# A decoder layer on one core: the last batch's residuals added in PSUM, second norms read from PSUM, another order of the tail

**Profile.** How to read it: one execution, slowest core, us unless ns; L and a number is a source line. 1 busy time by engine, 2 the same in 40 slices (tenths; PEclk the granted TensorE clock), 3 DMA queues, 4 the chain that set the end, 5 groups by cost and what they waited for, 6 DMA issues and landing times.

```text
span 260.1 us, 3530 instructions
## 1 busy us (share of the span) xinstructions
PE 187.4 (72%) x1052; PEld 100.6 (39%) x1054; DVE 194.6 (75%) x602; ACT 144.8 (56%) x247; POOL 82.0 (32%) x112
## 2 busy tenths in 40 slices
PE   7877899769986998999797767366999401106980
PEld 2343135325633545465265243344443100002970
DVE  5698976974699777965811794987487999898992
ACT  2643545845674566476542010075889993996244
POOL 5002002340127423632670400171001599200083
PEclk9995569997999999999977756555899955555896
DMA  3806410270006300000000003000000000000014
GB/s 83 266 21 142 144 38 24 66 193 2 3 27 138 101 4 1 7 0 4 0 0 0 0 0 79 18 9 0 0 0 1 3 0 0 0 0 1 0 40 121
DMA packets 7363, 9.99 MB, mean 38 GB/s; under 512 B 1017, under 2 KB 5197, under 8 KB 7057
## 3 DMA queue, kind: packets, MB, share of 16 engines
q1 hardware_dynamic: 7089, 9.70, 13.9%
q10 hardware_dynamic: 256, 0.08, 0.2%
HBM read 7.45 MB, written 2.24 MB: 37 GB/s over the span
## 4 chain that ended last, share of the span: by engine, by line
PE 47%; DVE 31%; issue 11%; DMA 4%; POOL 3%; ACT 3%; SPq 1%; ACTq 0%; POOLq 0%; DVEq 0%
PE ps L1174 7%; PE ps L1381 6%; PE ps L1196 6%; PE ps L1393 4%; DVE masked L773 4%; DVE early_q L1057 3%; PE ps L1152 3%; DVE stats L790 3%; DVE amax L1052 2%; PE ps L1209 2%; PE ps L1220 2%; PE ps L1263 2%; DVE early_x L1078 2%; PE ps L1267 2%; PE ps L1131 2%
## 5 line engine op out<-in xcount | busy, mean ns | idle before, releaser
L773 DVE CUSTOM_DVE_ANT_0 masked<-ps,maskf 128x128 bf16<-128x128 f32 (+3 forms) x128 | 57.0, 487 | 18.3 <-PE ps L1196 17.8
L554 ACT ACTIVATE early_p<-ps 128x384 f32<-128x384 f32 (+1 forms) x96 | 47.6, 527 | 30.9 <-PE ps L1152 16.7
L1196 PE MATMUL ps<-kstack,early_q 96*128 96x128 bf16 (+3 forms) x128 | 34.9, 333 | 11.1 <-DVE mpos L773 8.2
L507 POOL TENSOR_SCALAR_AFFINE_SELECT early_p<-early_p 128x512 f32<-128x512 f32 (+1 forms) x24 | 18.9, 791 | 60.2 <-ACT early_p L554 60.2
L1365 PE MATMUL ps<-ident,amax 128*128 128x128 f32 x10 | 3.6, 455 | 30.3 <-DVE amax L1017 30.3
L473 POOL TENSOR_SCALAR veps<-mv 128x4 f32<-128x4 f32 x12 | 4.6, 380 | 65.4 <-DVE mv L793 65.2
L1174 PE MATMUL ps<-early_p,vaug 128*32 128x512 f32 (+3 forms) x256 | 23.8, 470 | 1.4 <-POOL early_p L507 1.4
L1152 PE MATMUL ps<-early_q,kstack 99*128 99x512 bf16 (+1 forms) x64 | 23.6, 387 | 0.2 <-ACT early_q L646 0.2
L1381 PE MATMUL ps<-early_z,wT 128*128 128x512 f32 x48 | 22.5, 623 | 1.6 <-ACT early_p L711 1.5
L1196 PEld LDWEIGHTS ps<-kstack,early_q 96*128 96x128 bf16 x128 | 11.6, 105 | 30.3 <-DVE mpos L773 21.3
L537 POOL TENSOR_TENSOR early_p<-early_p,x1b 128x512 f32<-128x512 f32 x6 | 9.7, 1644 | 26.6 <-DVE amax L1052 26.6
(11 more groups left out here) (186 smaller groups left out, 434.9 us busy)
## 6 DMA issues: line engine op xcount, KB each, us to landing
early_q<-q_parts SPq DMA_DIRECT2D x18, 128.0 KB, 3.8
q_parts<-q SPq DMA_DIRECT2D x9, 128.0 KB, 1.7
early_xT<-in_xT_dram SPq DMA_DIRECT2D x4, 256.0 KB, 3.5
out_dram<-early_z SPq DMA_DIRECT2D x4, 256.0 KB, 2.3
wraw<-in_ffn_dram SPq DMA_DIRECT2D x1, 576.0 KB, 3.8
early_x<-in_dft_dram SPq DMA_DIRECT2D x2, 256.0 KB, 5.9
early_x<-in_idft_dram SPq DMA_DIRECT2D x1, 512.0 KB, 4.1
shift<-wrapped_weights SPq DMA_DIRECT2D x1, 480.0 KB, 3.7
```

The lines of the kernel that those rows point to most:

```text
L507: g.affine_select(out=v, in_=v, compare_op=ALU.is_ge, fill=0.0, base=0, pattern=pattern, channel_multiplier=-1).then_inc(probs_ready, 1)
L554: s.activation(probs[:, n % RING, 0:w], ps[:, n % AHEAD, 0:w], ACT.Exp, scale=SCALE).then_inc(exp_done, 1)
L773: ins = v.tensor_tensor_reduce(masked[m % 2][:, j * w:(j + 1) * w], ps[:, 3 + m % 2, j * w:(j + 1) * w], maskf[:, T - w:T], 1.0, LOWEST, A ...
L1196: last = mm(o, qstack[b % 3][0:NS, h0 + h, P * t:P * (t + 1)], kstack[b % 3][0:NS, 0:w], start=True, stop=True)
```

**Old kernel.**

| | before |
|---|---|
| median of 3 runs | 260.0 us (259.55 to 260.29) |
| profiled execution | 261.85 us, its span 260.1 us |
| PE busy | 187.4 us (72%) |
| DVE busy | 194.6 us (75%) |
| ACT busy | 144.8 us (56%) |
| POOL busy | 82.0 us (32%) |
| mean granted clock of TensorE | 0.808 |

**Task.**

```python
x = _layernorm(x + attn(x))
x = _layernorm(x + xattn(x, ctx_1024))
x = _layernorm(x + ffn(x))

# xattn: corr = irfft(q.real * k.real - 1j * q.imag * k.imag)
weights, delay = jax.lax.top_k(jnp.mean(corr, axis=(1, 2)), 12)   # per batch
tmp_corr = jax.nn.softmax(weights, axis=-1)
idx = (delay[:, :, None] + jnp.arange(L)) % L
out = jnp.einsum('bk,bkhdl->bhdl', tmp_corr, v[..., idx])
out = out @ Wo + bo

# ffn: act_qdq scales by the maximum of the whole tensor
x = act_qdq(x)
```

**Change tried.** The last batch's `x` and every batch's `x1b` are put into PSUM by a matmul with the identity, and the projection and the `shift` matmuls accumulate on them; VectorE takes the statistics and the normalised values straight from PSUM, without adds of its own. The last batch's bank 3 is split: its first tile stands in bank 7. VectorE sums the first inverse transform between the statistics and the first norm, and takes the second maximum of group 0 behind the product. GpSimd's last bias add waits for the fold. In the last second norm ScalarE does one tile and VectorE three, off the power itself. Constant matmuls (`warm_up`) stand in several places of TensorE's order. The banks of the tail's jobs are set by hand.

```diff
-    return banks + [6 + n % 2 for n in range(len(TAIL_JOBS))]
+    return banks + [6, 7, 6, 4, 7, 6, 7, 6]
+        def z2(b, t):
+            return ps[:, B + 3 if b == B - 1 and t == 0 else b, P * t:P * (t + 1)]
 # GpSimd
             inv_std(B - 1)
+            pool.wait_ge(fold_made, 2 * B)
             add_bo(B - 1)
 # GpSimd, inv_std
-                link(g.tensor_tensor(rstd[:, n], veps[:, :], half[:, :], ALU.pow))
+                ins = g.tensor_tensor(rstd[:, n], veps[:, :], half[:, :], ALU.pow)
+                if n == 2 * B - 1:
+                    ins.then_inc(rstd_last, 1)
+                    pool.wait_ge(rstd_last, 1)
+                else:
+                    link(ins)
 # ScalarE
             for b in range(B):
-                normalise(B + b, z2, x2, x2_made)
+                normalise(B + b, [z2(b, t) for t in range(NT)], x2[:, b], x2_made, range(NT if b < B - 1 else 1))
 # VectorE
+            def inverse_sums(g):
+                n = len(DELAY_GROUPS[g])
+                landed(dve, ("inverse", g))
+                src = bank(("inverse", g))
+                link(v.tensor_copy(codd[0:n, :], src[0:n, TH:T]))
+                if g > 0:
+                    dve.wait_ge(ecorr_made, g)
+                v.tensor_tensor(corr[0:n, 0:TH], src[0:n, 0:TH], codd[0:n, :], ALU.add)
+                v.tensor_tensor(corr[0:n, TH:T], src[0:n, 0:TH], codd[0:n, :], ALU.subtract)\
+                    .then_inc(freed(("inverse", g)), 1)
+                done(dve, ("inverse", g))
-            for job in TAIL_JOBS[:4]:
-                side(job)
-            normalise(B - 1, z1, x1[:, B - 1]).then_inc(x1_made, 1)
+            side(TAIL_JOBS[1])
+            proj = TAIL_JOBS[3]
+            z1_last = bank(proj).rearrange("p (t c) -> p t c", t=NT)
+            landed(dve, proj)
+            norm_stats(B - 1, [z1_last[:, t, :] for t in range(NT)])
+            inverse_sums(0)
+            normalise(B - 1, z1_last, x1[:, B - 1]).then_inc(x1_made, 1)
 # VectorE, largest_delays: the sums taken out; its last step is the first of delay_weights now
-                link(v.max(top2[0:n, :], corr2[0:n, :]))
+            def delay_weights(g):
+                n = len(DELAY_GROUPS[g])
                 link(v.max(top2[0:n, :], corr2[0:n, :]))
             largest_delays(0)
             side(("freq", B - 1))
             delay_weights(0)
+            inverse_sums(1)
             largest_delays(1)
             delay_weights(1)
             for b in range(B):
+                if b == B - 1:
+                    largest_x2(0)
                 dve.wait_ge(agg_filled, b + 1)
-                dve.wait_ge(x1b_made, b + 1)
-                link(v.tensor_tensor(z2[:, b], ps[:, b, :].rearrange("p (t c) -> p t c", t=NT), x1b[:, b], ALU.add))
-                norm_stats(B + b, z2[:, b])
-                if b >= 2:
-                    largest_x2(b - 2)
-            largest_x2(B - 2)
-            normalise(2 * B - 1, z2[:, B - 1], x2[:, B - 1], range(NT // 2, NT)).then_inc(x2_rest, 1)
+                norm_stats(B + b, [z2(b, t) for t in range(NT)])
+            largest_x2(1)
+            largest_x2(2)
+            n = 2 * B - 1
+            dve.wait_ge(rstd_last, 1)
+            dve.wait_ge(var_made, n + 1)
+            for t in range(1, NT):
+                ins = v.tensor_scalar(x2[:, B - 1, t, :], z2(B - 1, t), mv[:, n, t, 0:1], rstd[:, n, t:t + 1],
+                                      ALU.subtract, ALU.mult)
+            ins.then_inc(x2_rest, 1)
 # TensorE
-            for job in TAIL_JOBS:
-                if job[0] == "freq":
-                    freq(job, range(NT))
-            for b in range(B):
+            def put(out, rows):
+                mm(out, ident[:, :], rows.rearrange("p t c -> p (t c)"), start=True, stop=False)
+            def residual(b):
+                pe.wait_ge(x1b_made, b + 1)
+                if b == B - 1:
+                    done(pe, last_sum)
+                    put(z2(b, 0), x1b[:, b, 0:1])
+                    put(ps[:, b, P:T], x1b[:, b, 1:NT])
                 else:
-                    side(job)
+                    put(ps[:, b, :], x1b[:, b])
+            def delayed(b):
                 pe.wait_ge(shift_landed[b // (B - 1)], 16)
                 for t in range(NT):
-                    last = mm(ps[:, b, P * t:P * (t + 1)], shift[:, b, P * t:P * (t + 1)], vo[:, b, :],
-                              start=True, stop=True)
+                    last = mm(z2(b, t), shift[:, b, P * t:P * (t + 1)], vo[:, b, :], start=False,
+                              stop=(t == NT - 1 or b == B - 1 and t == 0))
                 last.then_inc(agg_filled, 1)
+            spectrum_sum, heads_2, turned, projected, first_inverse, spectrum, last_sum, last_inverse = TAIL_JOBS
+            side(spectrum_sum)
+            side(heads_2)
+            pe.wait_ge(xb_made, B)
+            put(bank(projected), x[:, B - 1])
+            side(turned)
+            residual(0)
+            side(projected)
+            side(first_inverse)
+            residual(1)
+            residual(2)
+            warm_up(5, 4)
+            freq(spectrum, range(NT))
+            warm_up(5, 1)
+            side(last_sum)
+            side(last_inverse)
+            residual(B - 1)
+            warm_up(5, 10)
+            for b in range(B - 1):
+                delayed(b)
+                warm_up(5, 1)
+            warm_up(5, 7)
+            delayed(B - 1)
             for b in range(B - 1):
                 x2_turn(b)
+                warm_up(0, 3)
+            x2_turn(B - 1)
             turn_max(0)
-            x2_turn(B - 1)
-            warm_up(1, 3)
+            warm_up(0, 6)
```

More of the change, by code:

```diff
@@ L233, in decoder_layer @@
         fold = sb("fold", [P, 2, NHALF, C])
-        z2, z3 = (a[:, 0:B * T].rearrange("p (b n c) -> p b n c", b=B, n=NT) for a in (early_q, early_x[:, W // 2:W]))
-        stats, mv = sb("stats", [P, NT, 6]), sb("mv", [P, 3 * B, NT, 2])
+        z3 = early_x[:, W // 2:W // 2 + B * T].rearrange("p (b n c) -> p b n c", b=B, n=NT)
+        stats, mv = sb("stats", [P, 2, NT, 6]), sb("mv", [P, 3 * B, NT, 2])
         veps, half = sb("veps", [P, NT]), sb("half", [P, NT])
@@ L313, in decoder_layer @@
         wrap_made = sem("wrap_made")
+        rstd_last, z1_read = sem("rstd_last_made"), sem("z1_last_read")
         wrap_in_dram, shift_landed = ([sem(f"{n}{g}") for g in range(2)] for n in ("wrap_in_dram", "shift_landed"))
@@ L689, in _, with normalise @@
             delay_exp(1)
-            def normalise(n, src, dst, made):
+            def normalise(n, src, dst, made, tiles=range(NT)):
                 act.wait_ge(rstd_made, n + 1)
-                for t in range(NT // 2 if n % B == B - 1 else NT):
-                    ins = s.activation(dst[:, n % B, t, :], src[:, n % B, t, :], ACT.Identity,
-                                       bias=shiftn[:, n, t:t + 1], scale=rstd[:, n, t:t + 1])
+                for t in tiles:
+                    ins = s.activation(dst[:, t, :], src[t], ACT.Identity, bias=shiftn[:, n, t:t + 1], scale=rstd[:, n, t:t + 1])
                 ins.then_inc(made, 1)
             for b in range(B):
-                normalise(B + b, z2, x2, x2_made)
+                normalise(B + b, [z2(b, t) for t in range(NT)], x2[:, b], x2_made, range(NT if b < B - 1 else 1))
             s.activation(scrap[:, 0:1], half[:, 0:1], ACT.Sigmoid)
@@ L752, in _ @@
             for b in range(B):
-                normalise(2 * B + b, z3, y3, y_made)
+                normalise(2 * B + b, [z3[:, b, t, :] for t in range(NT)], y3[:, b], y_made, range(NT if b < B - 1 else NT // 2))
         @block.vector
@@ L789, in norm_stats @@
                 for t in range(NT):
-                    ins = v.bn_stats(stats[:, t, :], z[:, t, :])
+                    ins = v.bn_stats(stats[:, n % 2, t, :], z[t])
                 link(ins)
                 for t in range(NT):
-                    ins = v.bn_aggr(mv[:, n, t, :], stats[:, t, :])
+                    ins = v.bn_aggr(mv[:, n, t, :], stats[:, n % 2, t, :])
                 ins.then_inc(var_made, 1)
@@ L842, in side @@
                     dve.wait_ge(freed(job), free_count(ORDER[job]))
-                    norm_stats(b, z1)
+                    norm_stats(b, [z1[:, t, :] for t in range(NT)])
                 elif kind == "freq":
@@ L959, in largest_delays @@
                 n = len(DELAY_GROUPS[g])
[L960 to L966, removed]
                 link(v.max(top1[0:n, :], corr[0:n, :]))
@@ L969, in largest_delays @@
                 link(v.match_replace(corr2[0:n, :], top1[0:n, :], corr[0:n, :], LOWEST))
-                link(v.max(top2[0:n, :], corr2[0:n, :]))
             def delay_weights(g):
                 n = len(DELAY_GROUPS[g])
+                link(v.max(top2[0:n, :], corr2[0:n, :]))
                 v.tensor_copy(sel[0:n, 0:TOPK - 8], top2[0:n, 0:TOPK - 8])
@@ L1113, in third_norm @@
                                             x2[:, b].rearrange("p t c -> p (t c)"), ALU.mult, ALU.add))
```

(4 more changed lines are left out.)

**Forecast.** It took one dependent chain through TensorE, VectorE and GpSimd, no engine full, to bound the changed stretch (about 138 to 182 us). Savings of about 8.8 us, less 0.8 for a clock fall, gave 260.0 - 8.0 = 252.0 us, between 248.5 and 256.0.

**Effect.** Faster: a run takes 2.8% less time than it did.

The kernel after takes 254.69 us (median; 251.25 to 259.10) against 259.77 us before in the same comparison; the ratio is 0.9715, 95% interval 0.9633 to 0.9798. Runs over 1.5% above the fastest of the same kernel count as slow and are left out of every ratio here; after the change these are the profiled run, 255.9 us, and the one of 259.10 us, so the ratio is that of the other two runs, and the two medians alone give 0.980. The change is faster, by 2 to 4%.

What follows compares the result with a forecast made beforehand.

Steps and rivals of the forecast that it cites:

- The second inverse lands 7 us earlier: In the tail, the second inverse transform was to land near 153 us instead of 160, 7 us earlier.
- The constant matmuls keep the clock up: On TensorE in the tail: projection from 2.06 to about 1.0 us, last inverse from 3.58 to 1.8, frequency sum about 1.1 saved.
- The first residual add takes 0.70 off the path: Last batch's residual add, on VectorE between projection and statistics, comes off the path: 0.70 us.
- About 1.0 of the second fold beside GpSimd's add, 0.7 for the second maximum, 0.8 for the first inverse's sums: VectorE's order: fold after the bias add (about 1.0 of 1.41 us), maximum behind the product (0.69), sums in GpSimd's wait (0.8).
- 1.0 behind the last weights, since the norms queue on GpSimd: Behind the second inverse, four adds leave VectorE, but norms queue on GpSimd, about 2.0 a batch: 1.0 of 2.6 us counted.
- 0.8 from the start of the feed-forward part: First projections of the feed-forward part start at the full clock: 0.8 us saved.
- The feared way to lose: Clock stays half; 1.7 us puts and constant matmuls delay the last transform some 4 us: about 261 us; slower, chance 0.06.

**Why the prediction came out in its range, and which steps missed.**

The prediction was 252.0 us, between 248.5 and 256.0; measured 254.69. The main cause of the gain is the one it named, in a stronger form than it had: TensorE at the granted clock of 1.00 and the closer order of VectorE and GpSimd, which need each other. In the tail, the way from the last copy of the attention heads to the first feed-forward matmul, the last weights (the values that say how much each of the twelve delays counts) ended 29.44 us behind that copy before and 22.75 us after: both together, with the adds in PSUM, saved 6.7 us in the profiled executions. The new order without the identity and constant matmuls saved 1.5 and gave no measurable time (ratio 0.9972, 0.9896 to 1.0049). Constant matmuls in the old order saved 1.6 (ratio 0.9882, 0.9798 to 0.9965). Putting the old order back into the changed kernel gave back 4.6 of the 6.7 us (ratio 0.9898, 0.9816 to 0.9979). Putting only the adds back on VectorE gave back 0.95 us, and the time, 254.41 us, is not told apart from that of the changed kernel.

The traces show the tie. In all six profiled executions with identity or constant matmuls ahead of the projection it ran at 1.00 and took 1.13 to 1.15 us; in both without them it ran at 0.50 and took 2.05 and 2.07. In the two kernels with such matmuls and VectorE's longer row of jobs TensorE then stood still for 2.85 us ahead of the last spectrum sum, and the clock fell both times. With the short row it stood still there for 0.72 us in the changed kernel, and for 0.93 without the constant matmuls, and the clock stayed at 1.00. Without the clock the new order was of no use: VectorE was done ahead of the product 2.0 us earlier than before and waited 2.09 us for a transform that took 3.62 us instead of 1.97. A short wait is no safe hold, though: with the adds back on VectorE the clock fell behind a wait of 0.71 us too, for about 3 us.

Step by step:

- "The second inverse lands 7 us earlier": seen from the last copy of the heads its sums start at 16.57 instead of 23.26 us, 6.7 us earlier. In the chain of waits the projection fell from 2.06 to 1.00 and the last inverse from 3.58 to 1.90, as reckoned at the full clock.
- "The constant matmuls keep the clock up": wrong for these. Without the tail's constant matmuls the clock was 1.00 up to the last inverse; the product, the last inverse's sums and the end of the last weights came within 0.01 us of the same moments; and the time was 254.61 us against 253.42 us with them, with overlapping intervals. The identity matmuls and the shorter waits were enough.
- "The first residual add takes 0.70 off the path": mis-sized. With the adds back on VectorE the product that VectorE forms from the transform, and for which TensorE waits, came only 0.27 us later, since reading PSUM lengthens the norm from 1.12 to 1.36 us and in the changed kernel the norm waits for the sums of the first inverse, which end 0.25 us behind GpSimd's power. The Trainium skill, VectorE: DVE Perf Modes, section "Why PSUM operands drop a tier", says that a PSUM operand takes an instruction out of the mode that uses both SBUF read ports; the 1.12 and 1.36 us agree in direction.
- "About 1.0 of the second fold beside GpSimd's add, 0.7 for the second maximum, 0.8 for the first inverse's sums": 2.5 in all; with only that order put back the product came 2.35 us later, and the fold took 1.49 beside the add instead of 0.42. The Trainium skill, SBUF — State Buffer, section "Who interferes with whom", describes an exclusive lock on a port pair that both engines share; these two numbers agree.
- "1.0 behind the last weights, since the norms queue on GpSimd": 1.15 in one profiled execution and -0.4 in another. In the first the step held: the chain of waits runs through three powers on GpSimd, one batch every 2.04 us. In the second it failed: the clock fell to 0.50 at about 158.2 us, behind the wait for the first read of the weights, and eight constant matmuls, 3.49 us long, kept the last shift matmuls waiting for about 3.3 us after their data; the chain runs through them. In the first execution that delay was about 1.5 us and not on the chain. Without the tail's constant matmuls this way was 15.16 us, only 0.2 less than before, with the queue on the chain and the clock at 0.50.
- "0.8 from the start of the feed-forward part": mis-sized, it was 1.8 (78.6 to 76.8 us from its first matmul to the end); 1.24 of it are the first 32 projections, 15.24 us before and 14.00 after.
- What the prediction left out: the attention part. In the first profiled execution it took 3.7 us longer than before with the same instructions, in a second one 1.5 us less. The profiled spans differ by 5.9 us: 7.8 from the tail, 1.8 from the feed-forward part, and 3.7 lost in attention. That this spread makes up most of the distance between 252.0 and 254.69 is likely but not shown, as the runs without a profile do not tell their parts.

Tail and feed-forward part together saved 9.6 us in one profiled execution and 8.1 in the other, against 8.0 forecast. That is close in part by luck, as the misses above go both ways.

The feared way to lose, a half clock with the identity matmuls in TensorE's way, did not come: each took 1.0 to 1.1 us, not 1.7, and stood mostly in waits, although four and not three of them stand ahead of the last transform. At the projection these matmuls are what kept the clock up.

**What to carry to other kernels.**

Where two engines take turns, look at the clock and the order together: here a shorter row of jobs on VectorE shortened TensorE's idle time, the clock mostly held, and TensorE's steps became shorter; measured one at a time, each half of this change was worth about a quarter of the pair (1.6 and 1.5 of 6.7 us up to the last weights). Matmuls that do work in such a wait are to be preferred to constant ones: here the constant ones brought nothing measurable, and those placed right ahead of matmuls that wait for a transfer held these up by 3.3 us when the clock had fallen. When the part that an edit does not touch moves by microseconds between executions, measure from a landmark behind it.

**What the runs showed of the hardware.**

The granted clock falls at different places of the same instruction stream: in the profiled executions the last copy of the heads started anywhere from 135.28 to 140.46 us. The stretches at 0.50 are not at the same places of the attention part in all of them. These are windows of the kernel after, with one such stretch between 80 and 90 us, and of its second execution, with one between 100 and 110 us:

```profile
80.00:90.00 10.00, 8.00 (x43) 3.72 (x44) 7.60 (x25) 3.86 (x9) 7.13 (x7) 0.83 0.62 133
100.00:110.00 10.00, 8.62 (x78) 4.93 (x78) 8.25 (x42) 6.18 (x13) 3.63 (x5) 1.00 0.01 4
```

```profile
80.00:90.00 10.00, 9.13 (x73) 5.57 (x74) 8.09 (x35) 5.29 (x12) 5.58 (x6) 1.00 0.43 106
100.00:110.00 10.00, 8.63 (x51) 3.68 (x51) 8.44 (x40) 4.92 (x10) 6.88 (x9) 0.83 0.02 5
```

The Trainium skill, TensorE: Matmul & The Clock Gate, section "What's actually happening", says that the gate judges in a free-running window that does not restart with the kernel; the moving dips agree with that, though no run here set the phase on purpose.

The length of TensorE's standstill alone does not tell whether its clock falls. In the kernel before it fell at about 139.7 us, right behind a standstill of 0.90 us:

```profile
139.40 0.83 PE L1258 MATMUL ps<-ident,attn 128*128 128x128 f32 x4 [0.90 <-DVE attn L833]
```

In the changed kernel without the tail's constant matmuls it stayed at 1.00 across a standstill of 1.32 us:

```profile
148.14 1.97 PE L1237 MATMUL ps<-early_x,fold 128*128 128x256 f32 x8 [1.32 <-DVE fold L982]
```

With constant matmuls and the old order it fell both times behind a standstill of 2.85 us, about 0.5 us after TensorE had taken up work again. What exactly tips the clock was not tried.
